# A fused transformer block and graph attention on one core: another order of work in four places

**Profile.** One profiled execution on the slowest core, in us unless ns is written; L12 is line 12 of the kernel. 1 busy time (PEld: TensorE's weight loads), 2 busy tenths in 40 slices (PEclk: granted clock), 3 DMA queues, 4 the chain that ended last, 5 costly groups with the idle time before them and its releaser, 6 DMA issues.

```text
span 450.4 us, 10447 instructions
## 1 busy us (share of the span) xinstructions
PE 416.5 (92%) x3684; PEld 371.5 (82%) x3684; DVE 349.9 (78%) x775; ACT 243.1 (54%) x475; POOL 167.5 (37%) x180
## 2 busy tenths in 40 slices
PE   3969999999999999999999999999999999989995
PEld 3856799879896898779897998789887998679884
DVE  1577568968988789868988789868997799868564
ACT  6336536564736564656636564656646472647223
POOL 7710116042633245043623255043704252334524
PEclk9959999999999999999999999999999999999999
DMA  7980620045001520053001610052001600110000
GB/s 259 328 242 3 170 74 1 1 120 126 25 3 49 129 67 24 1 149 91 23 1 48 166 50 1 16 154 71 23 1 53 164 23 4 26 54 23 1 2 23
DMA packets 19705, 31.46 MB, mean 70 GB/s; under 512 B 2256, under 2 KB 12000, under 8 KB 19424
## 3 DMA queue, kind: packets, MB, share of 16 engines
q1 hardware_dynamic: 19680, 31.13, 24.0%
HBM read 16.16 MB, written 2.11 MB: 41 GB/s over the span
## 4 chain that ended last, share of the span: by engine, by line
issue 37%; PE 27%; POOL 17%; DVE 11%; DMA 4%; ACT 2%; POOLq 1%; SPq 1%; DVEq 0%
PE bk L1003 6%; POOL hT_lo_part L431 4%; POOL s L471 3%; PE bk L1028 3%; PE bk L1118 3%; PE bk L1080 3%; PE bk L1012 2%; PE bk L1152 2%; PE bk L1053 2%; DMA KS<-mask_scratch 2%; DVE mx L742 2%; POOL acc L460 1%; POOL x L440 1%; PE bk L994 1%; POOL x L464 1%
## 5 line engine op out<-in xcount | busy, mean ns | idle before, releaser
L742 DVE TENSOR_REDUCE mx<-bk 128x2 f32<-128x512 f32 x128 | 84.1, 684 | 8.2 <-PE bk L1053 7.8
L1053 PE MATMUL bk<-KS,QS 126*128 126x256 f32 x256 | 54.0, 299 | 5.0 <-DVE mx L742 4.1
L1080 PE MATMUL bk<-QS,KS 128*128 128x256 f32 x256 | 53.7, 302 | 0.3
L451 POOL TENSOR_TENSOR adj_i<-adj_i,edge 128x880 f32<-128x880 f32 x8 | 15.3, 1919 | 100.8 <-DVE cnt L768 100.8
L611 ACT ACTIVATE cw_f<-bk 128x512 f32<-128x512 f32 x64 | 36.3, 595 | 26.4 <-PE bk L1080 25.5
L1053 PEld LDWEIGHTS bk<-KS,QS 126*128 126x128 f32 x256 | 39.4, 194 | 9.8 <-DVE mx L742 8.1
L471 POOL TENSOR_TENSOR s<-s,mx 128x320 f32<-128x320 f32 x32 | 23.3, 729 | 60.7 <-DVE mx L893 60.7
L1080 PEld LDWEIGHTS bk<-QS,KS 128*128 128x128 f32 x256 | 37.7, 188 | 9.8 <-issue 5.7
L611 ACT ACTIVATE PT_late<-bk 128x512 f32<-128x512 f32 x64 | 36.3, 596 | 7.1 <-PE bk L1080 6.1
L431 POOL TENSOR_TENSOR hT_lo_part<-hT_lo_part_f,cw 128x512 fp32r<-128x512 f32 x24 | 32.0, 1334 | 17.4 <-DVE cw L793 17.2
L514 ACT ACTIVATE hT_lo_part_f<-bk,col 128x256 f32<-128x256 f32 x64 | 26.8, 472 | 16.4 <-PE bk L1003 15.8
(11 more groups left out here) (153 smaller groups left out, 1122.0 us busy)
## 6 DMA issues: line engine op xcount, KB each, us to landing
QS<-qp SPq DMA_DIRECT2D x24, 256.0 KB, 4.3
KS<-kp SPq DMA_DIRECT2D x24, 256.0 KB, 3.6
adj_i<-in_adj SPq DMA_DIRECT2D x8, 440.0 KB, 3.3
xt<-in_x SPq DMA_DIRECT2D x8, 256.0 KB, 3.2
x<-in_x SPq DMA_DIRECT2D x8, 256.0 KB, 2.7
out<-acc SPq DMA_DIRECT2D x8, 256.0 KB, 2.2
ow_lo_f<-in_ow_w SPq DMA_DIRECT2D x1, 1280.0 KB, 10.7
gw<-in_gat_w SPq DMA_DIRECT2D x1, 1280.0 KB, 14.2
```

Of the source, the lines that this page charges most:

```text
L742: nc.vector.tensor_reduce(mx[:, t, n:n + 2], S_BK[j % 2][:].rearrange("p (h q) -> p h q", h=2), AX_X, ALU.max).then_inc(max_done, 1)
L1053: last = mm(S_BK[j % 2][:, i * L:(i + 1) * L], QS[0:SCORE_K, n + i, t * P:(t + 1) * P], KS[0:SCORE_K, n + i, :], start=True, stop=True)
L1080: last = mm(ST_BK[n % 2][:, t * L:(t + 1) * L], KS[:, n, t * P:(t + 1) * P], QS[:, n, :], start=True, stop=True)
```

**Timings so far.**

- median of 3 runs: 453.01 us
- the profiled execution's own time: 452.2 us
- its span: 450.4 us
- TensorE busy: 416.5 us (92%)
- VectorE busy: 349.9 us (78%)
- ScalarE busy: 243.1 us (54%)
- GpSimd busy: 167.5 us (37%)
- TensorE waits on VectorE's maxima (L742) ahead of scores (L1053): 4.1 us, 9 times
- TensorE waits on the rounding of nT2 (L967): 2.5 us, 6 times
- TensorE waits on the casts of hT (L793): 2.4 us, 6 times
- TensorE waits on sf (L833) ahead of transposes: 2.2 us, 7 times
- TensorE waits on v (L815) ahead of transposes: 1.0 us, 5 times
- one unit's maxima on VectorE (L742), mean: 0.684 us

**Task.**

```python
normed = _adaln(x, cond, w_adaln1, b_adaln1)              # nT, transposed
q, k, v = normed @ wq.T + bq, normed @ wk.T + bk, normed @ wv.T + bv
attn = softmax(q @ k.T / sqrt(16))                        # per head, 16 heads
x = x + (attn @ v) @ wo.T + bo                            # x1
normed = _adaln(x, cond, w_adaln2, b_adaln2)              # nT2
h = gelu(normed @ w1.T + b1)                              # hT, 256 x 1024
v = x + h @ w2.T + b2                                     # v
self_feat = concat(v, q_cond) @ W_self.T + b_self         # sf
for d in range(2):
    kv = self_feat[:, :20]                                # kvT
    qh, kh = self_feat @ Wq[d].T + bq[d], kv @ Wk[d].T + bk[d]
    w = softmax(where(mask, qh @ kh.T / 4, NEG) + label_bias)
    output += (w @ kv) @ Wout[d] + bout[d]                # VB holds kv @ Wout
out = v + relu(output)
```

**Patch.** On VectorE, the casts of hT to their rounded part come one after the other; the low part that VectorE computes, the maxima of units 0 and 1 and the row normalisation of xt follow. ScalarE writes the rounded part of nT2 straight from PSUM and the float32 nT2 after it; VectorE computes the low part alone, after graph_out(2). On TensorE, the first passes of the hidden layer go by k, each after its own half of nT2; the transposes of xt move from piece 2 to piece 9 of the MLP's second product; shifted(1) comes ahead of the transposes of v, next_queries(1) ahead of the transposes of sf; graph_value_rows moves to directly behind the key rows, into bank 5, and graph_values on VectorE ahead of heads_out(0). ScalarE's program is otherwise as it was.

```diff
--- before.py
+++ after.py
@@ -200,11 +200,6 @@
         bk = [ctx.enter_context(nc.psum_tensor(f"bk{i}", [P, 512], F32)) for i in range(8)]
         QK_BK = bk[4], bk[0]
         S_BK, ST_BK, MAX_BK = bk[0:2], bk[2:4], (bk[7], bk[6], bk[6])
-
-        def values_bank(a):
-
-            return bk[1] if a is None else bk[7]
-
 
         w_cond, w_cond2, w_qkv, w_ow1 = sem("w_cond"), sem("w_cond2"), sem("w_qkv"), sem("w_ow1")
         w_w2, w_gat, w_gsq = sem("w_w2"), sem("w_gat"), sem("w_gsq")
@@ -582,7 +577,7 @@
                                              bias=col[:, C_BSELF + k:C_BSELF + k + 1]).then_inc(sfT_hi, 1)
 
                 def graph_key_rows():
-                    act.wait_ge(kh_psum, b + 1)
+                    act.wait_ge(vp_psum, b + 1)
                     act.wait_ge(khT_psum, b)
                     nc.scalar.activation(khr[:], bk[5][:, 0:P], ACT.Copy).then_inc(khr_done, 1)
 
@@ -659,10 +654,11 @@
                     act.wait_ge(h_psum, NM // 2 * a)
                     if b is None:
                         act.wait_ge(ada_done, 8)
-                    for k in range(ND):
-                        nc.scalar.activation(nT2_f32[:, k], bk[2][:, k * L:(k + 1) * L], ACT.Identity,
-                                             bias=ada[:, 1, 2 + k, bass.ds(a, 1)],
-                                             scale=ada[:, 1, k, bass.ds(a, 1)]).then_inc(nT2_done, 1)
+                    for dst, done in ((nT2[0], nT2_hi), (nT2_f32, nT2_done)):
+                        for k in range(ND):
+                            nc.scalar.activation(dst[:, k], bk[2][:, k * L:(k + 1) * L], ACT.Identity,
+                                                 bias=ada[:, 1, 2 + k, bass.ds(a, 1)],
+                                                 scale=ada[:, 1, k, bass.ds(a, 1)]).then_inc(done, 1)
 
             every_batch(act, step)
 
@@ -791,19 +787,21 @@
                     for j in range(NM // 2):
                         dve.wait_ge(gelu_done, NM * b + 2 * j + 2)
                         nc.vector.tensor_copy(hT[0][:, 2 * j:2 * j + 2], hT_f32[:, 2 * j:2 * j + 2]).then_inc(hT_hi, 1)
-                        if j == 0:
-                            rows_normalised()
-                        if j == HT_LOW_DVE:
-                            dve.wait_ge(hT_hi, NM // 2 * b + j + 1)
-                            nc.vector.tensor_tensor(hT[1][:, 2 * j:2 * j + 2], hT_f32[:, 2 * j:2 * j + 2],
-                                                    hT[0][:, 2 * j:2 * j + 2], ALU.subtract).then_inc(hT_low_dve, 1)
+                    maxima(0)
+                    dve.wait_ge(hT_hi, NM // 2 * (b + 1))
+                    j = HT_LOW_DVE
+                    nc.vector.tensor_tensor(hT[1][:, 2 * j:2 * j + 2], hT_f32[:, 2 * j:2 * j + 2],
+                                            hT[0][:, 2 * j:2 * j + 2], ALU.subtract).then_inc(hT_low_dve, 1)
+                    maxima(1)
+                    rows_normalised()
                     if a is None:
                         edge_counts()
                 else:
                     rows_normalised()
                     if a is not None:
                         weight_parts(4, ow1_f32, ow1)
-                maxima(0, 1, 2, 3, 4, 5)
+                    maxima(0, 1)
+                maxima(2, 3, 4, 5)
                 middle_maxima(0)
                 maxima(6, 7, 8)
                 middle_maxima(1)
@@ -871,11 +869,11 @@
 
                 def graph_values():
 
-                    dve.wait_ge(vp_psum, b + 1)
+                    dve.wait_ge(khr_done, b + 1)
                     dve.wait_ge(o2_psum, U * b)
                     nc.vector.tensor_tensor(
                         VB[:, :, :, 0:CV].rearrange("p d c (j g) -> p (d c) j g", j=CH),
-                        values_bank(a)[:, 0:P].rearrange("p (e o g) -> p e o g", o=1, g=HD)
+                        bk[5][:, 2 * P:3 * P].rearrange("p (e o g) -> p e o g", o=1, g=HD)
                         .to_broadcast([P, ND2 * NC, CH, HD]),
                         mask4.rearrange("p (o j q) -> p o j q", o=1, q=1).to_broadcast([P, ND2 * NC, CH, HD]),
                         ALU.mult).then_inc(vb_done, 1)
@@ -905,6 +903,8 @@
                         rden2[:, u].rearrange("p (c j o) -> p c j o", j=CH, o=1).to_broadcast([P, NC, CH, HD]),
                         ALU.mult).then_inc(o2_done, 1)
 
+                if b is not None:
+                    graph_values()
                 heads_out(0)
                 if a is not None and b is None:
                     weight_parts(5, gsq_f32, gsq)
@@ -918,7 +918,6 @@
                     edge_sums()
                 heads_out(1)
                 if b is not None:
-                    graph_values()
                     if a is not None:
                         edge_bias()
                     graph_scores(0)
@@ -961,11 +960,8 @@
                                             row[:, R_BV:R_BV + 1].rearrange("p o (h d) -> p o h d", d=HD)
                                             .to_broadcast([P, NT, NH, HD]), ALU.add).then_inc(v_done, 1)
 
-                def parts_for_mlp():
-                    for k in range(ND):
-                        dve.wait_ge(nT2_done, ND * a + k + 1)
-                        nc.vector.tensor_copy(nT2[0][:, k], nT2_f32[:, k]).then_inc(nT2_hi, 1)
-                    dve.wait_ge(nT2_hi, ND * (a + 1))
+                def low_part_for_mlp():
+                    dve.wait_ge(nT2_done, ND * (a + 1))
                     nc.vector.tensor_tensor(nT2[1], nT2_f32, nT2[0], ALU.subtract).then_inc(nT2_lo, 1)
 
                 if h is not None and a is None:
@@ -973,10 +969,10 @@
                 if b is not None:
                     graph_out(0)
                     graph_out(1)
-                if a is not None:
-                    parts_for_mlp()
-                if b is not None:
                     graph_out(2)
+                if a is not None:
+                    low_part_for_mlp()
+                if b is not None:
                     graph_out(3)
 
             every_batch(dve, step)
@@ -1085,19 +1081,28 @@
 
 
 
+                def hidden(m):
+                    return bk[G_BK[m // 2]][:, m % 2 * L:(m % 2 + 1) * L]
+
+                if b is not None:
+                    pe.wait_ge(w_split, 4)
+                    pe.wait_ge(quest_done, 1)
+                    for k in range(ND):
+                        pe.wait_ge(nT2_hi, ND * b + k + 1)
+                        for m in (0, 2):
+                            if k == 0 and not (isinstance(b, int) and b == 0):
+                                pe.wait_ge(o2_done, U * (b - 1) + m // 2 + 1)
+                            for n in (0, 1):
+                                mm(hidden(m), w1[PASSES[n][0]][:, k, m * P:(m + 1) * P], nT2[0][:, k, 0:L],
+                                   start=(n == 0 and k == 0), stop=False)
                 everything = range(3)
-                for m, passes in ((0, (0, 1)), (2, (0, 1)), (0, (2,)), (1, everything), (2, (2,)),
-                                  *((m, everything) for m in range(3, NM))):
+                for m, passes in ((0, (2,)), (1, everything), (2, (2,)), *((m, everything) for m in range(3, NM))):
                     if b is not None:
-                        if m == 0 and 0 in passes:
-                            pe.wait_ge(nT2_hi, ND * (b + 1))
-                            pe.wait_ge(w_split, 4)
-                            pe.wait_ge(quest_done, 1)
                         if m % 2 == 0 and 0 in passes and not (isinstance(b, int) and b == 0):
                             pe.wait_ge(o2_done, U * (b - 1) + m // 2 + 1)
                         if m == 0 and 2 in passes:
                             pe.wait_ge(nT2_lo, b + 1)
-                        last = project(bk[G_BK[m // 2]][:, m % 2 * L:(m % 2 + 1) * L], w1, nT2, m * P, passes)
+                        last = project(hidden(m), w1, nT2, m * P, passes)
                         if m % 2:
                             last.then_inc(h_psum, 1)
 
@@ -1123,7 +1128,7 @@
                                 keep_warm(9, bk[0])
                     if j in SCORES_AT:
                         scores(SCORES_AT.index(j))
-                    if j == 2 and h is not None:
+                    if j == 9 and h is not None:
                         pe.wait_ge(ln1, 5 * (h + 1))
                         transpose_tokens(bk[5], xt).then_inc(xnT_psum, 1)
                         if a is None:
@@ -1185,11 +1190,9 @@
 
                 def graph_value_rows():
 
-                    if a is not None:
-                        pe.wait_ge(qh_done, ND2 * ND * b + ND)
                     for k in range(ND):
                         for j in range(CH):
-                            last = mm(values_bank(a)[j * KROW:(j + 1) * KROW, 0:P], kvT[:, k],
+                            last = mm(bk[5][j * KROW:(j + 1) * KROW, 2 * P:3 * P], kvT[:, k],
                                       gout[:, k, j * P:(j + 1) * P], start=(k == 0), stop=(k == ND - 1))
```

(18 more changed lines are left out.)

**Estimate beforehand.** The prediction took TensorE to bound the loop, working 416.5 of 450.4 us. From 453 us it added 15 for the new stop, subtracted 5 for waits won, giving 463, and added 1 for moved waits: 464 us, range 456 to 471.

**Outcome.** Slower: a run takes 5.3% more time than it did.

The changed kernel took 476.71 us (median of 5 runs, 473.70 to 477.25) against 452.25 us before (5 runs, the three above among them), a ratio of 1.053 with a 95% interval of 1.050 to 1.056. It is slower by 24.5 us. The profiled execution took 473.70 us, its span was 471.9 us.

What follows compares the result with a forecast made beforehand.

Steps and rivals of the forecast that it cites:

- 1 us for waits that only move: On top of the net 463 us: 1 us added for the weight of waits that only move, giving 464 us.
- the gain of 5 us: TensorE's waits on VectorE: direct rounded nT2, earlier casts and reordered transposes remove at most 12.2 us; 5 us credited.
- TensorE bounds the loop: Whole loop: TensorE works 416.5 of 450.4 us, so it sets the time.
- the aimed-at waits: TensorE's waits on VectorE for nT2, casts, score maxima, v and sf: 2.5 + 2.4 + 4.1 + 2.2 + 1.0 = 12.2 us.
- The new stop ahead of score unit 8: ScalarE's maxima copy behind normed_in delays VectorE's unit 6 maxima, idling TensorE: 2.1 us in each of seven steps, 15 us.
- a start 0.7 us lower: Kernel before the change: the forecast's sum started from 453 us.
- The strongest way to the other side: TensorE at unit 6: earlier casts cut the ScalarE wait to 0.3 us a step, about 444 us; faster by over 1%: 0.09.

**Why the prediction was wrong.**

The main cause of the measured 24.5 us is the move of xt's transposes from piece 2 to piece 9 of the MLP's second product. ScalarE's copy of the score maxima and GpSimd's sum for v both stand in program order behind work that waits for those transposes. The move alone, on the kernel before, took 472.72 us against 452.38, or 20.3 us. With the copy and the sum put ahead, the changed kernel took 459.50 us, and with the transposes in piece 4 it took 459.03 us, against 476.71.

The forecast was 464 us, made up of 15 us for the stop that the late transposes cause, less 5 us for waits that the rest of the change would win, and 1 us for waits that only move. The step that failed is the gain of 5 us. Point by point:

- **TensorE bounds the loop, and the aimed-at waits are short (12.2 us in the run).** This held. TensorE's busy share was 92%, and the kernel with all of the change but the late transposes and the new order of casts, low part and normalisation won only 1.7 us.
- **The new stop ahead of score unit 8.** The prediction traced it through ScalarE's order: 1.7 us idle ahead of unit 8 and 0.4 behind it, 2.1 us in each of seven steps, 15 us. The trace has 1.57 us ahead of unit 8. From unit 6 to unit 9 TensorE took 5.60 us instead of 3.07; less the 0.44 us by which the transposes lengthen that stretch (unit 6 to unit 7 took 1.39 instead of 0.95), that is 2.09 us. The mechanism and its size per step were right. The time differs by 17.7 us between the changed kernel and the one with the transposes in piece 4, and the two profiled spans by 16.1 us: six full steps bring about 2 us each, the first step 2.9 us, and a fall of the clock in one full step 1.2 us. In the first step, which has no MLP to fill the stop, one wait on the maxima took 2.73 us against 0.30 before, and the first low part of nT2 began at 68.72 instead of 65.11. That a second program, GpSimd's sum for v, stood behind the same transposes was not foreseen; in the changed kernel the first stop hid it.
- **The clock.** No term stood for it. In the stretch from 16 to 40 us the granted clock was 0.66 against 0.79 before, 0.67 with the late transposes alone, and 0.79 again with ScalarE's copy put first: it falls where the first stop stands. One of the full steps took 53.77 us instead of 52.57, with the clock at 0.57 for 4 us behind idle times of 1.04 and 1.57 us. The Trainium skill, page "TensorE: Matmul & The Clock Gate", Part 1, says that the clock is granted by TensorE's recent activity at one of two levels, 1.2 or 2.4 GHz; the trace agrees, with 1.00 before the stop and 0.51 in the lowest 2 us behind it.
- **The gain of 5 us: this is the step that failed.** The prediction took 5 of the 12.2 us of waits as won. It named that the low part and the row normalisation now stand between score maxima, but gave that no price of its own. Measured apart, the direct nT2 and the other reorderings won 1.7 us (450.65 us with casts, low part, normalisation and transposes of xt put back), while the new order of casts, low part and normalisation cost 8.4 us (459.03 against 450.65 us). So the term was +6.7 us instead of -5, which is 11.7 of the 12.7 us by which the forecast was short. The late transposes bring 2.7 more; the 1 us added for moved waits and a start 0.7 us lower go the other way. Taken in the other order, the late transposes alone cost 20.3 us and all the rest on top of them 4.2 us, which is still a loss.
- **Why only 1.7 us were won.** The direct nT2 and the other reorderings mostly exchanged waits. TensorE's waits on maxima, nT2, casts, sf and v and those that took their place add up to 12.5 us in the kernel before and to 11.6 us with these parts of the change alone: the waits on sf and v fell from 3.2 to 0.5 us, but the transposes of the maxima waited 2.5 instead of 0.3 us, the shifted scores 1.4 us that were not there before, and the wait of 2.5 us on the rounded nT2 became one of 2.7 us on the low part, since the float32 values now come second.
- **Why the new order on VectorE cost time.** The casts came earlier, but the third of them now begins while GpSimd makes its low parts: 1.55 us instead of 0.41, and TensorE waits for it (3.8 us in the run against 0.8 with the old order). The low part (1.39 us, also beside GpSimd) and the normalisation (0.72 us) stand between maxima that TensorE waits for (6.5 us against 3.7), where before the maxima of units 0 to 3 ran in one row of 2.57 us. VectorE did not get more work by it: its busy time is 349.6 against 348.8 us. Before, GpSimd lengthened the two normalisations (1.77 us, now 0.72) and the low part (1.66 us, now 1.39) instead of the cast. The Trainium skill, page "SBUF — State Buffer", section "Who interferes with whom", states that a VectorE cast in a two-port mode, or a VectorE instruction with two SBUF inputs, shares a port pair with GpSimd and that the one that began first keeps it to its end; the trace agrees, with the cast at 1.55 us beside GpSimd and at 0.43 us when GpSimd was held back.
- **The strongest way to the other side (444 us: earlier casts let TensorE reach unit 6 so early that the stop costs little).** It did not come about. TensorE reached unit 6 at 15.92 us after its transposes for nT2 began (222.79 to 238.71), against 15.64 before (211.24 to 226.88), though the transposes of xt no longer lay in that stretch.

The shares add up in this way: the new order on VectorE 8.4 us, the late transposes 17.7 us on top of it, the rest of the change -1.7 us, together 24.4 of 24.5 us. The first two are not independent, since the late transposes alone cost 20.3 us.

Not settled: how the 8.4 us divide between the cast that collides with GpSimd and the plain order of VectorE's work, and whether piece 4 instead of piece 2 has a part in them. Holding back one GpSimd operation removed the wait on the casts but lengthened the last cast, and the kernel took 462.54 us, 2.5 to 3.5 us more. No kernel was run in which the operations don't meet at all.

**What to carry to other kernels.**

When an instruction is moved, follow not only its consumer but everything that stands behind that consumer in its engine's program: here 0.5 us of transposes, moved 7 pieces later, stopped ScalarE's copy for the maxima and GpSimd's sum for v, neither of which needs them. A stop can hide a second one of nearly the same length, so a mended order is judged by the time and not by the vanished wait (putting ScalarE's copy first removed 13 us of waits on maxima and brought 10 us of waits on v). And work that is "only moved" is free only where nothing waits behind its new place: the moved casts, low part and normalisation cost 8.4 us with no more work on VectorE.

**What the runs showed of the hardware.**

- TensorE's clock can fall for some microseconds behind short stops. In one step of the changed kernel, idle times of 1.04 and 1.57 us stood ahead of a stretch at 0.57; a later step with the same idle times (341.90 and 349.09 us) kept the full clock. Why it fell in the one and not in the other is open. The windows of that step (length, busy times, granted clock):

```profile
278.12:296.00 17.88, 14.47 (x112) 13.20 (x112) 13.80 (x28) 8.94 (x17) 8.14 (x8) 1.00 0.04 15
296.00:300.00 4.00, 4.00 (x22) 3.99 (x21) 3.43 (x6) 1.12 (x3) 1.20 (x3) 0.57 0.01 4
300.00:331.89 31.89, 31.30 (x310) 27.62 (x309) 25.17 (x61) 19.53 (x42) 9.75 (x11) 1.00 0.32 85
```

- With ScalarE's copy put first, a single idle time of 1.70 us ahead of the transposes of v was followed by the same fall, 0.62 in the next stretch, and such steps took 53.74 instead of 52.19 us:

```profile
240.60:242.00 1.40, 1.40 (x10) 1.29 (x11) 1.40 (x3) 0.71 (x2) 0.00 (x0) 0.86 0.00 0
242.00:246.00 4.00, 4.00 (x24) 4.00 (x24) 2.23 (x6) 0.97 (x2) 0.00 (x0) 0.62 0.00 0
```

- A VectorE cast of 128x512 float32 takes 0.41 to 0.43 us alone and up to 1.57 us when it begins while GpSimd subtracts tiles of the same size; GpSimd's operation then keeps its 1.3 to 1.4 us. Where both began almost together, at 229.59 us in the changed kernel, it was GpSimd's that took longer, 1.57 us.
